# The sixteen identity products of a box convolution, issued as TensorE turns

## The chip, the cores and the metric

The kernel runs on one core of a Trainium2 chip. The metric is the device time of one execution in microseconds (us); the kernel before took 755.34 us, the median of three runs from 755.22 to 755.76.

## The reference, cut to what matters

The input is 32 images of 64 channels of 16 x 16 pixels. A convolution block, an attention block and a mixture-of-experts block follow one another.

```python
a = avg @ w1.T + b1; m = mx @ w2.T + b2
wt = softmax((m - a).reshape(b * c, 1, K, K), axis=1)      # one entry on that axis
y = conv(x.reshape(1, b * c, h, w), wt, padding=1, feature_group_count=b * c) + bias
return y + x                                               # x is _gn(x) of the caller
...
x = x + _L0_conv_ref(_gn(x), ...)
t = _to_tokens(x)                                          # pixels become rows, channels columns
t = t + _L1_attn_ref(_ln_t(t), ...)
t = t + _L1_ffn_ref(_ln_t(t), ...)                         # 8 experts, the best 2 of each token
```

The softmax runs over an axis of length one, so every filter weight is 1, and the convolution is the sum over a 3 x 3 box of the normalised image. What goes on to the attention is `x + gn(x) + bias + box(gn(x))`, turned so that tokens lie on partitions.

## The kernel before, in words

The 8192 tokens go through in eight groups of four images (`NG = 8`), 1024 tokens each. A group is loaded with (image, channel) pairs on the 128 partitions, twice (`s` = 0, 1), and the pixels in the free dimension. The engines follow five separate orders written out by hand, one per engine, and meet in semaphores; nothing reorders the work of an engine.

There are two parts. In the ramp (`ramp`, iterations 0 to 4) each iteration works on several groups at different stages: `a` in the convolution and the first normalisation, `b` in the bucket attention, `c` in the MLP, `d` in the router, `e` in the scatter of rows to the experts. From iteration 5 (`MIX`) to 9 the remaining groups' stages are mixed with bursts of expert tiles (`mixed_iteration`, `burst`), of 256 rows each; a long last burst of expert tiles and the final sums end the kernel.

The convolution of one group goes as follows. VectorE takes the channel statistics, GpSimd the power -0.5 (line 483), ScalarE writes the normalised image `xpad` (1027) and `xres = x + gn(x) + bias` (1033), VectorE adds three neighbours of each row into `hsum` (1321, 1322). TensorE then does the rest in `convolution(a, s)`: for each of four blocks of 128 pixels it multiplies four pieces with the identity and lets them accumulate in PSUM, the block of `xres` (line 658) and the rows of `hsum` at three heights (line 660). The image is the stationary operand and the identity the moving one, so the sum comes out turned, tokens on partitions. These are sixteen products in a group, eight for each `s`. ScalarE copies the PSUM bank into `tok` (1040), VectorE centres it (1325, 1326), GpSimd takes the power (`token_rstd`, 494), VectorE normalises (1344), and TensorE turns the result (`turn_n1`, 673).

In the ramp TensorE's order around it is: value products (`values`, 714), `convolution(a, 0)`, `turn_n2` (761), scores of pairs 0 and 1 (725), `places` (816 to 818), `convolution(a, 1)`, first MLP layer (`fc1`, 776), scores 2, turns of the probabilities (`turn_prob`, 737), scores 3, and so on to `attend` (751) and the second MLP layer (`fc2`, 786). In iterations 5 to 7 it is scores 2, `convolution(a, 0)`, scores 3, `convolution(a, 1)`, `turn_prob`. VectorE's `centre_scores` (1388, 1390) follows each score, and the next score into the same bank waits for it.

Elsewhere the kernel already turns tiles on TensorE with `turn = nc.tensor.transpose` (lines 673, 703, 737, 761, 796, 831, 896), each with the tile as stationary operand and the identity moving, each into a place of its own.

Of the kernel before, what the change touches and what calls it, by code (L numbers as in the profile page):

```python
# [72 lines left out]
def hybrid_block(nc, x, consts, smalls, weights, out):  # L73
    with ExitStack() as ctx:
        def sb(name, shape, dt=F32):
            return ctx.enter_context(nc.sbuf_tensor(name, shape, dt))
# [13 lines left out]
        def const_of(name, p=P):  # L90
            return const[0:p, CONST_AT[name][0]:CONST_AT[name][1]]
# [4 lines left out]
        ident = const_of("ident")  # L96
# [36 lines left out]
        hsum = sb("hsum", [P, 2, HH + 2, WW])  # L133
        xres = sb("xres", [P, 2, HH, WW])
# [495 lines left out]
        def _(pe):  # L630
            mm = nc.tensor.matmul
# [4 lines left out]
            for a in range(2):  # L636
                last = mm(bk12[:, 1, a:a + 1], fc1_n[0:C, a * P:(a + 1) * P], b2, start=True, stop=True)
# [12 lines left out]
            def convolution(a, s):  # L650
                pe.wait_ge(conv_ready, a + 1)
                pe.wait_ge(xres_ready, 2 * a + 2)
                if a >= MIX:
                    pe.wait_ge(ysum_ready, 2 * BURSTS[a, 0][1] - 2)
                for f in range(2):
                    o = t_ps[:, (2 * s + f) * P:(2 * s + f + 1) * P]
                    h0 = f * HH // 2
                    mm(o, xres[:, s, h0:h0 + 8, :], ident, start=True, stop=False)
                    for dy in range(3):
                        last = mm(o, hsum[:, s, h0 + dy:h0 + dy + 8, :], ident, start=False, stop=dy == 2)  # L660
                if s == 1:
                    last.then_inc(t_ready, 1)

# [249 lines left out]
            def iteration(i, a=None, b=None, c=None, d=None, e=None):  # L913
# [12 lines left out]
                run(b, keys)  # L926
                run(b, values)
                run(a, convolution, 0)
                run(c, turn_n2)
                run(b, scores, 0)  # L930
                run(b, scores, 1)
                run(d, places)
                run(a, convolution, 1)
                run(c, fc1, 0)
                run(b, scores, 2)
# [12 lines left out]
            def mixed_iteration(i, a=None, b=None, c=None, d=None):  # L948
# [48 lines left out]
                run(c, router)  # L997
                run(b, scores, 2)
                run(a, convolution, 0)
                run(b, scores, 3)  # L1000
                run(a, convolution, 1)
# [857 lines left out]
```

## Time and profile before

| what | value |
|---|---|
| median of three runs | 755.34 us |
| the runs | 755.22 to 755.76 us |
| span of the profiled execution | 755.4 us |
| TensorE matmul busy | 626.2 us (83%), 4582 instructions |
| VectorE busy | 476.8 us (63%) |
| GpSimd busy | 366.4 us (49%) |
| ScalarE busy | 362.7 us (48%) |
| matmuls of lines 658 and 660 | 64 and 192 |

The span reaches from the first instruction to the last of the one execution that was profiled. A busy share is a mean over stages that have different limits. The chain of waits is followed back from the last instruction to what released it, so it tells in each stage what sets the time. The granted clock of TensorE is given as a share of full speed: 1.00 stands for 2.4 GHz, 0.50 for 1.2 GHz.

### The profile page before, as it was taken

Reading aid. Unit: us, or ns where it says so; the run is one execution under the profiler, and the core shown is the slowest. Engines: PE = TensorE matmul, PEld = TensorE weight load, DVE = VectorE, ACT = ScalarE, POOL = GpSimd, SP = SyncE. Lnnn points to the kernel's source line nnn. Section 1 sums busy time; section 2 is a strip of 40 time slices with the busy share of each in tenths; the row PEclk is TensorE's granted clock in tenths of the full one; section 3 lists DMA queues with packets and bytes.
Section 4 is the critical chain, followed back from the end, with each engine's and each line's share of the span. In section 5 each row is a group of like instructions: output and inputs, shape, how many; then the busy total and the mean of one; then the engine's idle time right before and its main releaser. Section 6 shows DMA issues by size and latency. Waiting matters only on the chain.

```text
span 755.4 us, 14149 instructions
## 1 busy us (share of the span) xinstructions
PE 626.2 (83%) x4582; PEld 471.4 (62%) x4582; DVE 476.8 (63%) x1206; ACT 362.7 (48%) x710; POOL 366.4 (49%) x378
## 2 busy tenths in 40 slices
PE   1487788888489798799999999979987999999950
PEld 1466677777266675668657776657665677777730
DVE  2236677778427775577767877577666555555535
ACT  1133546456155454555557564655555554454520
POOL 2202232666802627764873548544755744334340
PEclk9759797969569899999999999999997999999985
DMA  2000000011133314242351516041632855555509
GB/s 77 14 15 1 14 1 16 19 43 61 39 122 103 109 44 125 101 148 92 109 152 47 171 43 201 26 130 59 180 101 88 235 168 161 155 164 162 163 8 332
DMA packets 46617, 75.50 MB, mean 100 GB/s; under 512 B 7488, under 2 KB 30048, under 8 KB 46544
## 3 DMA queue, kind: packets, MB, share of 16 engines
q1 hardware_dynamic: 35600, 57.67, 25.5%
q0 software_dynamic: 8640, 12.74, 5.0%
q10 hardware_dynamic: 2304, 4.20, 1.5%
q8 instruction: 37, 0.61, 0.3%
q14 instruction: 36, 0.29, 0.1%
HBM read 58.56 MB, written 16.47 MB: 99 GB/s over the span
## 4 chain that ended last, share of the span: by engine, by line
PE 49%; DVE 14%; POOL 14%; issue 13%; ACT 4%; DMA 4%; SPq 1%; POOLq 0%; ACTq 0%; DVEq 0%
PE bk L876 17%; PE bk L889 9%; POOL expert_rows L539 8%; PE bk L786 3%; DVE units L1558 3%; PE bk L660 3%; PE bk L751 2%; PE bk L725 2%; PE bk L831 2%; PE bk L681 2%; PE bk L776 2%; DMA srow<-expert_results 2%; POOL expert_results L547 2%; PE bk L896 1%; PE bk L714 1%
## 5 line engine op out<-in xcount | busy, mean ns | idle before, releaser
L876 PE MATMUL bk<-xs,wbuf 64*128 64x256 f32 x1704 | 209.7, 390 | 8.3 <-DVE units L1558 4.3
L547 POOL DMA_INDIRECT expert_results<-yout,xin x142 | 140.5, 990 | 138.2 <-DVE yout L1569 103.6
L1558 DVE TENSOR_TENSOR units<-bk,silu 128x512 f32<-128x512 f32 x213 | 143.9, 688 | 88.0 <-ACT silu L1135 87.2
L876 PEld LDWEIGHTS bk<-xs,wbuf 64*128 64x128 f32 x1704 | 161.4, 189 | 53.7 <-issue 26.3
L539 POOL DMA_INDIRECT expert_rows<-srow,pos x128 | 129.2, 1009 | 70.6 <-issue 35.6
L1135 ACT ACTIVATE silu<-bk 128x512 f32<-128x512 f32 x213 | 124.9, 596 | 76.5 <-PE bk L876 76.3
L889 PE MATMUL bk<-units,wbuf 128*64 128x256 f32 x852 | 108.6, 390 | 3.8 <-DVE ysum L1565 3.5
L889 PEld LDWEIGHTS bk<-units,wbuf 128*64 128x64 f32 x852 | 55.3, 137 | 39.3 <-issue 11.2
L1129 ACT ACTIVATE ysb<-bk 128x256 f32<-128x256 f32 x71 | 27.2, 383 | 85.5 <-PE bk L889 85.5
L494 POOL TENSOR_TENSOR rr<-vare,c_mhalf 128x16 f32<-128x16 f32 x8 | 23.5, 2935 | 77.5 <-DVE vare L1338 77.5
L725 PE MATMUL bk<-kblk,qt 65*128 65x256 f32 x128 | 34.6, 399 | 6.1 <-DVE ssub L1390 6.0
L751 PE MATMUL bk<-vblk,prob_t 128*128 128x144 f32 x256 | 38.5, 304 | 1.4 <-ACT prob_t L1082 1.4
L751 PEld LDWEIGHTS bk<-vblk,prob_t 128*128 128x128 f32 x256 | 34.7, 201 | 5.0 <-ACT prob_t L1082 4.9
L831 PE MATMUL bk<-const,xin 128*128 128x128 f32 x142 | 28.9, 297 | 8.6 <-ACT silu L1135 7.0
L1075 ACT ACTIVATE prob<-ssub 128x512 f32<-128x512 f32 x32 | 19.7, 626 | 31.2 <-DVE ssub L1390 31.2
L1124 ACT ACTIVATE xs<-bk 128x256 f32<-128x256 f32 x71 | 26.1, 380 | 16.7 <-PE bk L831 16.7
L660 PE MATMUL bk<-const,hsum 128*128 128x128 f32 x192 | 33.9, 326 | 0.0
L786 PEld LDWEIGHTS bk<-small,hid 128*128 128x128 f32 x256 | 31.0, 199 | 4.6 <-ACT hid L1098 4.3
L786 PE MATMUL bk<-small,hid 128*128 128x128 f32 (+1 forms) x256 | 31.8, 282 | 1.9 <-ACT hid L1098 1.9
L831 PEld LDWEIGHTS bk<-const,xin 128*128 128x128 f32 x142 | 15.5, 145 | 28.6 <-issue 26.0
L1388 DVE TENSOR_REDUCE smax<-bk 128x16 f32<-128x512 f32 x32 | 21.8, 682 | 16.3 <-PE bk L725 16.0
L660 PEld LDWEIGHTS bk<-const,hsum 128*128 128x128 f32 x192 | 31.5, 243 | 0.0
(192 smaller groups left out, 950.1 us busy)
## 6 DMA issues: line engine op xcount, KB each, us to landing
wbuf<-in_weights SPq DMA_DIRECT2D x71, 576.0 KB, 3.9
xin<-expert_rows SPq DMA_DIRECT2D x71, 130.0 KB, 3.5
expert_results<-yout,xin POOLq DMA_INDIRECT x142, 3.1
xg<-in_x SPq DMA_DIRECT2D x8, 256.0 KB, 2.8
expert_rows<-srow,pos POOLq DMA_INDIRECT x128, 2.4
srow<-expert_results SPq DMA_DIRECT2D x8, 256.0 KB, 5.3
srow<-expert_results ACTq DMA_DIRECT2D x8, 256.0 KB, 6.1
out<-hid ACTq DMA_DIRECT2D x8, 256.0 KB, 5.6
```

The source lines that it names most:

```text
L539: g.indirect_dma_start(rows[0:NE * REG, :], bass.IndirectOffsetOnAxis(ap=pos[:, d, k, j:j + 1], axis=0), srow[:, d % ROW_SLOTS, k, j, :], ...
L547: g.indirect_dma_start(results[:, :], bass.IndirectOffsetOnAxis(ap=xin[:, t % X_SLOTS, h, ROW - 1:ROW].bitcast(U32), axis=0), yout[:, t % ...
L660: last = mm(o, hsum[:, s, h0 + dy:h0 + dy + 8, :], ident, start=False, stop=dy == 2)
L725: last = mm(bk12[:, p % 2, bp * 256:(bp + 1) * 256], qt[:, j * P:(j + 1) * P], kblk[:, m, :, :].rearrange("c h m -> c (h m)"), start=True, ...
L751: last = mm(bk5[:, at:at + 2 * (C + HEADS)].rearrange("p (r c) -> p r c", r=2), prob_t[:, p % 2, 2 * bp + ch, :], vblk[:, m, ch, :].unsque ...
L786: last = mm(y_of(c)[:, j:j + n, :], hid[:, a, par, q * P:(q + 1) * P], fc2_s[:, a, :].unsqueeze(1).broadcast_to([P, n, C]), start=a == 0, ...
L831: last = turn(xt_of(t)[:, h * P:(h + 1) * P], xin[:, t % X_SLOTS, h, 0:2 * C], ident)
L876: last = mm(bank[:, ch * MT:(ch + 1) * MT], wbuf[part, t % W_SLOTS, at:at + P], xs[part, t % 2, :], start=True, stop=True)
L889: last = mm(y_bank(t)[ch * C:(ch + 1) * C, 0:MT], wbuf[:, t % W_SLOTS, at:at + C], units[:, t % 2, q, ch * MT:(ch + 1) * MT], start=q == 0 ...
L1129: f(ysb[:, t % 2, :], y_bank(t)[:, 0:MT], ACT.Copy).then_inc(ysb_ready, 1)
L1135: f(silu[:, q, :], h1_ps[q], ACT.Silu).then_inc(silu_ready, 1)
L1558: tt(units[:, t % 2, q, :], h3_ps[q], silu[:, q, :], ALU.mult).then_inc(unit_ready, 1)
```

## The change

The two matmul calls of `convolution` get one more argument each. Operands, order, the start and stop flags of the accumulation, the places in PSUM and the semaphores are as they were.

```diff
-                    mm(o, xres[:, s, h0:h0 + 8, :], ident, start=True, stop=False)
+                    mm(o, xres[:, s, h0:h0 + 8, :], ident, start=True, stop=False, is_transpose=True)
                     for dy in range(3):
-                        last = mm(o, hsum[:, s, h0 + dy:h0 + dy + 8, :], ident, start=False, stop=dy == 2)
+                        last = mm(o, hsum[:, s, h0 + dy:h0 + dy + 8, :], ident, start=False, stop=dy == 2, is_transpose=True)
```

## Rows read from the trace of the kernel before

**Rows 1.** The page: busy time, then the chain by engine and by line.

```profile
PE 626.2 (83%) x4582; PEld 471.4 (62%) x4582; DVE 476.8 (63%) x1206; ACT 362.7 (48%) x710; POOL 366.4 (49%) x378
...
PE 49%; DVE 14%; POOL 14%; issue 13%; ACT 4%; DMA 4%; SPq 1%; POOLq 0%; ACTq 0%; DVEq 0%
PE bk L876 17%; PE bk L889 9%; POOL expert_rows L539 8%; PE bk L786 3%; DVE units L1558 3%; PE bk L660 3%; PE bk L751 2%; PE bk L725 2%; PE bk L831 2%; PE bk L681 2%; PE bk L776 2%; DMA srow<-expert_results 2%; POOL expert_results L547 2%; PE bk L896 1%; PE bk L714 1%
```

**Rows 2.** Groups by line: operation, out<-in, shapes, count | busy us, mean ns | idle before.

```profile
L660 PE MATMUL bk<-const,hsum 128*128 128x128 f32 x192 | 33.9, 326 | 0.0
L737 PE MATMUL bk<-const,prob 128*128 128x128 f32 x128 | 18.6, 283 | 3.7 <-ACT prob L1075 3.7
L658 PE MATMUL bk<-const,xres 128*128 128x128 f32 x64 | 15.9, 339 | 4.6 <-DVE hsum L1322 4.6
```

**Rows 3.** The chain around group 0's convolution: start us, length us, what.

```profile
18.39 0.79 PE bk L658 x2
19.18 1.28 PE bk L660 x6
...
24.19 0.61 ACT tok L1040
```

**Rows 4.** The chain at two sets of eight existing turns.

```profile
511.17 1.71 PE bk L737 x8
...
516.50 0.87 PE bk L737 x8
```

**Rows 5.** The chain in iteration 1, and one step ahead of it.

```profile
36.34 3.79 PE bk L681 x16
...
50.03 0.43 PE bk L658 x2
...
53.38 0.88 PE bk L725 x4
...
57.02 0.66 DVE vblk L1380 x2
```

**Rows 6.** The chain in iteration 2, from the convolution to the second MLP layer.

```profile
84.14 0.43 PE bk L658 x2
...
87.50 0.44 PE bk L761 x4
...
89.66 0.22 PE bk L658 x2
...
98.60 3.53 PE bk L786 x32
```

**Rows 7.** Stretches: from:to, their length, busy us of five engines, PEclk, DMA share, GB/s.

```profile
83.90:87.20 3.30, 3.30 (x18) 3.30 (x17) 0.28 (x1) 1.12 (x5) 0.00 (x0) 0.50 0.23 79
87.40:90.70 3.30, 3.30 (x24) 3.09 (x23) 1.83 (x3) 0.41 (x1) 0.00 (x0) 1.00 0.00 0
...
295.60:298.90 3.30, 2.42 (x21) 1.79 (x17) 1.66 (x6) 2.17 (x5) 2.14 (x4) 1.00 0.53 95
299.00:302.30 3.30, 3.30 (x23) 2.40 (x24) 1.32 (x3) 1.41 (x2) 2.66 (x4) 1.00 0.98 303
...
510.60:513.90 3.30, 3.30 (x15) 2.87 (x14) 3.06 (x10) 1.23 (x2) 1.16 (x2) 0.50 0.48 160
514.00:517.30 3.30, 2.61 (x23) 2.39 (x21) 2.92 (x14) 1.44 (x3) 0.00 (x0) 1.00 0.00 0
```

**Rows 8.** TensorE's timeline in the third of those stretches.

```profile
296.07 0.60 PE L761 MATMUL bk<-const,n 128*128 128x128 f32 x4
...
297.03 1.06 PE L673 MATMUL bk<-const,n 128*65 128x128 f32 x8
```

**Rows 9.** Timelines of GpSimd and VectorE: idle time before, and its releaser, in brackets.

```profile
176.05 3.04 POOL L494 TENSOR_TENSOR rr<-vare,c_mhalf 128x16 f32<-128x16 f32 x1 [3.15 <-DVE vare L1338]
...
259.67 0.69 DVE L1388 TENSOR_REDUCE smax<-bk 128x16 f32<-128x512 f32 x1 [0.86 <-PE bk L725]
...
354.72 0.36 DVE L1395 RECIPROCAL rden<-bk 128x32 f32<-128x32 f32 x1 [0.50 <-PE bk L751]
```

## The prediction, made before the changed kernel ran

> **What bounds the kernel now.** I read the page first. TensorE is busy for 626.2 of 755.4 us and makes 49% of the chain that ended last; the convolution's line 660 alone has 3% of that chain, some 20 us [rows 1]. A busy share says nothing of one stage, so the groups by line came next, for what one product is: lines 658 and 660 have 64 and 192 matmuls, but the code makes 8 x 4 = 32 and 8 x 12 = 96 products, so each product is two instructions. The existing turns of line 737 are 8 x 4 x 4 = 128 and show 128: one instruction each, of the same 128*128 by 128x128 shape [rows 2]. Third, the chain of waits at the places where the convolution stands, for what each instruction costs and who waits. Group 0's lies wholly on the chain, between VectorE's row sums and ScalarE's copy into `tok` [rows 3]; in iterations 1 and 2 its first half does, and in iteration 2 the second half too [rows 5, 6]. Last, the granted clock of short stretches: in the ramp it stands at 0.50 (1.2 GHz) while the first half of the convolution runs and at 1.00 (2.4 GHz) right behind it [rows 7]. The reader is to see there that the piece of work that gets shorter is also the work after which the clock rose; iterations 2 and 3 and group 5 have the same pattern, the first of them is shown.
>
> **The change, part by part.** Nothing is moved: no queue, DMA, wait or semaphore differs. What goes is one instruction of each pair with its weight load: 256 matmuls become 128.
>
> *One instruction.* At the low clock six matmuls of line 660 take 1.28 us, 0.213 each [rows 3]; at full clock two of line 658 take 0.22, 0.11 each [rows 6]. Eight existing turns take 1.71 us at the low clock, 0.214 each, and 0.87 at full clock, 0.109 each [rows 4]. So a turn costs one of the two instructions, and a product halves: 0.43 to 0.21 us, or 0.22 to 0.11. No row shows a turn that adds onto PSUM. From above a product is bounded by what it costs now, from below by zero; the matmuls of line 660 add onto PSUM at 0.213, as fast as the turns that do not, so I take the turn's price.
>
> The Trainium skill (TensorE: Matmul & The Clock Gate, Terms, the entry on xbus) calls transpose mode four times faster for FP32. By it a product would fall to a quarter, the saving would be half as large again, and the time would be about 745.6, an estimate from that entry; the existing turns at half a product disagree.
>
> *Group 0.* From 18.39 to 24.19 are 5.80 us, mostly at the low clock [rows 3]. Sixteen turns at 0.214 take 3.42, with 0.06 to the copy 3.5. TensorE then idles until the normalised group comes back, so all of it is on the path: saved 2.3 us, whatever the clock does.
>
> *Group 1.* The first half runs from 50.03 to 53.38, 3.35 us; eight turns take 1.71, saved 1.64. Behind it come scores 0, 0.88 us at full clock [rows 5]. If the clock is not yet up, they take 1.76 and 0.76 is left. From there VectorE sets the pace: it ends the value blocks at 57.68 before it turns to `tok`, so the second half hides behind it [rows 5]. Bounds 0.7 and 1.6; I take 1.0, nearer to the low clock.
>
> *Groups 2 and 3.* TensorE is on the chain without a gap from 84.14 to 102.1 [rows 6]. The first half takes 3.36 us (84.14 to 87.50), saved 1.65; the second half, sixteen instructions at 0.11, saves 0.89. With the clock unchanged at each instruction that is 2.5 a group. But the clock rose at the end of the first half, and the turns end 1.65 us earlier. If it rises at the same distance from the convolution's start, 1.65 us of `turn_n2` and scores run at half speed, which lose 0.83: 1.7 is left. For each further 3.4 us (as long as the first half took) at the low clock another 1.7 us is lost: 0.0, then -1.7. Bounds -1.7 and 2.5; I take 1.2, nearer to the rise at the same distance.
>
> *Group 4.* Here GpSimd's scatter is on the chain, and TensorE counts only through the 3.15 us that GpSimd waits for VectorE's variance, which hangs on `tok` [rows 9]. Bounds 0 and 2.5; I take 0.5, as VectorE has scores of its own to do ahead of it.
>
> *Groups 5 to 7.* VectorE sets the pace around the scores. It waits 0.86 us for scores 3, queued behind the first half in group 5, and 0.50 us for `attend` in group 6, of which group 7 has the like [rows 9]. Bounds 0 and 1.9; I take 0.8.
>
> *What else hangs on the clock.* Line 681 took 3.79 us in one iteration at the low clock [rows 5], which at full clock is half. If some such stretch that was warm turns cold, up to 1.9 us go; I take -0.5, bounds -1.9 and 0.
>
> The sum is 2.3 + 1.0 + 2 x 1.2 + 0.5 + 0.8 - 0.5 = 6.5 us. The profiled span, 755.4, is the median within 0.1 us, so the sum comes off the median: 755.3 - 6.5 = 748.8. All gains at their best make 13.3 (742.0), all at their worst -2.3 (757.6).
>
> **Do turns hold and raise the clock?** The rises in the ramp follow convolution matmuls [rows 7], so it matters whether turns do the same. From 295.60 to 298.90 TensorE does little but turns: four of `turn_n2` and eight of `turn_n1`, beside two pairs of line 896 and the tail of a burst [rows 8]; the clock is 1.00 there and in the stretch behind it [rows 7]. In the stretch from 510.60 the clock is 0.50, eight turns fill 1.71 of 3.30 us [rows 4], and from 514.00 it is 1.00 [rows 7]. Both speak for turns that count as work.
>
> The Trainium skill (TensorE: Matmul & The Clock Gate, Part 4: PE-mode transpose) says the opposite, that the full clock does not engage for transpose mode because it is not counted as TensorE work in the same way. The trace speaks against it; it is the first rival.
>
> **Rivals.**
>
> 1. *Slower: turns do not raise the clock.* Then in iterations 2 and 3 the low clock lasts until `attend` is through. From 84.14 to 98.60 the kernel now needs 14.5 us [rows 6]; it would need 1.7 for the turns and twice the other 11.1 less 0.9, 20.4: 22.1, a loss of 7.6 a group. With 2 us for group 4 and the 3.0 saved in groups 0 and 1 that is 14.2 slower: 769.5. It decides against the change from the point where the low clock lasts some 7 us past the convolution's start. For it: every rise in the ramp of the kind shown follows the convolution. Against it: the two stretches above. 6%.
> 2. *The clock comes back late.* Turns count, but half as much of them is done, with scores of 65 rows between the two halves, and the rise comes one or two stretches later in both groups. Then groups 2 and 3 give 0 to -3.4, and with the small gains gone too the time is 754.5 to 757.5. For it: the first half was only just done when the clock rose [rows 6, 7]. 11%.
> 3. *The change does not do what it says*: a turn that accumulates is issued in two passes again, or costs twice a plain one. 755.3, no change. Against it: the existing turns. 5%.
> 4. *Everything on the chain is saved*, GpSimd's wait included: under 743. 3%.
>
> **How the numbers follow.** The forecast, 743 to 753.8 with 748.8 as its time, has 75%. What a measurement can tell from no change is 0.2%, 1.5 us. Faster by more than that are the forecast and rival 4: 78%. Within it are rival 3 and 8 of rival 2's 11: 13%. Slower are rival 1 and the rest of rival 2: 9%. The range from 743.5 to 756.5 takes in the forecast and nearly all of rivals 2 and 3; rivals 1 and 4 stay outside.
>
> **What would show it.** Lines 658 and 660 with 32 and 96 matmuls, and sixteen of them in group 0 within some 3.5 us, confirm the price of a turn; a product of 0.43 us at the low clock would refute it, one of 0.11 would bear out the skill's entry. The granted clock behind each convolution in the ramp tells the rivals apart: 1.00 within 3.4 us of its start is the forecast, 7 us rival 2, none before `attend` rival 1. The start of line 761 in iteration 2, now 87.50, should come 4 to 7 us earlier, and GpSimd's scatter behind the ramp 5 to 7. If that lead is there at 160 us and gone at 500, the mixed part has taken it back, and the sum was wrong to carry it through.

## The result and the profile after

The changed kernel takes 748.96 us (median; 746.02 to 750.21), the kernel before beside it 755.28 (753.66 to 755.76): a ratio of 0.9902, interval 0.988 to 0.9924, so 6.3 us faster. The profiled execution after has a span of 748.1 us and took 750.21, the slowest of its four. An execution's time lies 2.1 us above its span, so the profiled execution of before, with a span of 755.4, was some 2 us slower than the timed ones. The two traces are compared span with span: 7.3 us.

The page after, beside [rows 1]: busy time, the granted clock by slices, the chain by engine.

```profile
PE 616.1 (82%) x4454; PEld 456.7 (61%) x4454; DVE 476.8 (64%) x1206; ACT 362.4 (48%) x710; POOL 366.5 (49%) x378
...
PEclk9998797979579899899999999999997999999985
...
PE 46%; DVE 17%; POOL 14%; issue 13%; ACT 5%; DMA 3%; SPq 1%; POOLq 0%; ACTq 0%; DVEq 0%
```

There are 128 matmuls fewer, TensorE's share of the chain falls from 49 to 46% and VectorE's rises from 14 to 17%: part of what TensorE gave up, VectorE took over. The groups by line, beside [rows 2]:

```profile
L660 PE MATMUL bk<-const,hsum 128*128 128x128 f32 x96 | 20.2, 337 | 0.0
L658 PE MATMUL bk<-const,xres 128*128 128x128 f32 x32 | 10.9, 342 | 4.6 <-DVE hsum L1322 4.6
```

One instruction a product now, 96 and 32, as the turns of line 737 have in [rows 2]. (The means are of overlapping matmuls; what one costs is read from the chain.) The chain around group 0's convolution, beside [rows 3]:

```profile
18.34 0.47 PE bk L658
18.81 0.64 PE bk L660 x3
...
22.05 0.61 ACT tok L1040
```

Three turns take 0.64, 0.213 each, though they add onto PSUM: half of the product before. From 18.34 to 22.05, where `tok` starts, are 3.71 us instead of 5.80, and `tok` starts 2.14 earlier. In before most of the second half ran at full clock (six matmuls in 0.67), which is why the convolution has not quite halved.

To see where the rest came from, the table follows the start of the same instruction through both traces, up to the end of the span.

| Landmark | before | after | lead | this part | predicted |
|---|---|---|---|---|---|
| group 0: line 681 of iteration 1 | 36.34 | 34.20 | 2.14 | +2.14 | 2.3 |
| group 1: GpSimd's `rr` | 61.28 | 58.09 | 3.19 | +1.05 | 1.0 |
| then line 681 of iteration 2 | 71.46 | 68.96 | 2.50 | -0.69 | -0.5 (elsewhere on the clock) |
| group 2: `t_all` | 102.23 | 98.85 | 3.38 | +0.88 | 1.2 |
| group 3: `t_all` | 140.72 | 136.91 | 3.81 | +0.43 | 1.2 |
| group 4: GpSimd's `rr` | 176.05 | 170.32 | 5.73 | +1.92 | 0.5 |
| group 5: GpSimd's `rr` | 277.16 | 269.48 | 7.68 | +1.95 | 0.8 with groups 6 and 7 |
| groups 6, 7, bursts: end of the span | 755.4 | 748.1 | 7.3 | -0.4 | |

**Groups 2 and 3.** The granted clock around group 2's convolution, beside the first two of [rows 7]: from:to, length, busy us of PE, PEld, DVE, ACT, POOL, clock, DMA share, GB/s.

```profile
81.50:84.80 3.30, 3.30 (x15) 3.17 (x14) 0.19 (x1) 1.03 (x5) 0.00 (x0) 0.50 0.24 79
84.80:88.10 3.30, 2.38 (x17) 1.91 (x15) 2.57 (x4) 1.19 (x3) 0.00 (x0) 1.00 0.00 0
```

The clock still rises, 3.2 us after the first turn, so turns do not hold it down; that they count as much as the matmuls is shown by the kernel with each turn twice, below. The chain in the same place, beside [rows 6]:

```profile
81.64 0.21 PE bk L658
81.86 0.64 PE bk L660 x3
...
83.35 0.85 PE bk L761 x4
84.20 1.24 PE bk L725 x4
85.46 0.70 DVE smax L1388
...
87.45 0.59 ACT n2t L1092
88.08 1.13 PE bk L776 x4
```

Line 761 starts 4.15 us earlier (87.50 to 83.35), 1.65 of them this group's first half, as worked out. Line 761 and the first four matmuls of the scores, partly at the low clock now, take 2.09 instead of 1.31, which gives 0.78 back. After that the chain leaves TensorE: the second half of the convolution is no longer on it. VectorE reads the scores, ScalarE has the exponentials and `n2t` to do, and line 776 waits for `n2t`, in TensorE's timeline:

```profile
88.08 1.13 PE L776 MATMUL bk<-n2t,fc_s 64*128 64x512 f32 x4 [0.92 <-ACT n2t L1092]
```

The 0.89 us that the second half saves fall into that wait of 0.92. In before `n2t` was ready at 91.40, just ahead of line 776 at 91.45, as ScalarE's timeline there shows:

```profile
90.82 0.58 ACT L1092 ACTIVATE n2t<-bk 128x512 f32<-128x512 f32 x1
```

In group 3 the clock rises later, 4.1 us after the first turn, and the work behind the first half pays for it:

```profile
119.96 0.85 PE bk L761 x4
120.81 1.70 PE bk L725 x4
```

These two take 2.55 us; in before they took 1.31. So of the first half's 1.69 some 0.45 are left, and 0.43 is the lead that group 3 adds.

**Group 1.** The lead at `rr` is the one forecast: the first half takes 1.65 us less, and four scores behind it 1.47 instead of 0.88, as the clock rose at 50.7, in their midst. Then 0.69 is lost. The chain there, before and then after:

```profile
61.28 2.93 POOL rr L494
...
66.05 0.65 PE bk L673 x4
66.70 3.60 PE bk L751 x16
...
71.46 2.07 PE bk L681 x16
```

```profile
58.09 2.93 POOL rr L494
...
62.87 1.11 PE bk L673 x4
63.99 3.84 PE bk L751 x16
...
68.96 2.06 PE bk L681 x16
```

Four turns of line 673 take 1.11 instead of 0.65, and the matmuls of line 751 3.84 instead of 3.60: together the 0.7 that is lost. Line 681 takes the same in both. The stretches before and then after show why:

```profile
64.00:67.00 3.00, 1.61 (x12) 1.37 (x13) 2.52 (x3) 1.43 (x4) 1.71 (x3) 0.97 0.00 0
67.00:70.00 3.00, 3.00 (x14) 3.00 (x14) 0.00 (x0) 0.33 (x1) 1.01 (x1) 0.50 0.00 0
```

```profile
61.00:68.00 7.00, 6.20 (x27) 5.79 (x28) 2.52 (x3) 1.58 (x3) 2.54 (x3) 0.52 0.00 0
```

While GpSimd computes `rr`, TensorE has little to do in both kernels; the clock was low for 3.4 us behind that before, and is low for 6.8 after (60.9 to 67.7).

**Group 4.** VectorE's timeline, before and then after, with the idle time ahead of an instruction in brackets:

```profile
161.74 0.23 DVE L1473 TENSOR_TENSOR peq<-prest,pk 128x64 f32<-128x64 f32 x1
...
166.53 0.69 DVE L1388 TENSOR_REDUCE smax<-bk 128x16 f32<-128x512 f32 x1 [2.55 <-PE bk L725]
```

```profile
157.94 0.22 DVE L1473 TENSOR_TENSOR peq<-prest,pk 128x64 f32<-128x64 f32 x1
...
160.82 0.69 DVE L1388 TENSOR_REDUCE smax<-bk 128x16 f32<-128x512 f32 x1 [0.63 <-PE bk L725]
```

The lead grows from 3.80 us at the first of these two lines to 5.71 at the second. VectorE had waited 2.55 us for the first scores, which stand behind the convolution's first half in TensorE's order; it waits 0.63 now. GpSimd's wait of [rows 9] shrinks with it, from 3.15 to 1.23.

```profile
170.32 3.04 POOL L494 TENSOR_TENSOR rr<-vare,c_mhalf 128x16 f32<-128x16 f32 x1 [1.23 <-DVE vare L1338]
```

**Group 5.** VectorE's wait of 0.86 for scores 3 [rows 9] is gone, and so is most of a second one, for `attend` (line 751), before and then after:

```profile
264.76 0.36 DVE L1395 RECIPROCAL rden<-bk 128x32 f32<-128x32 f32 x1 [1.26 <-PE bk L751]
```

```profile
257.09 0.36 DVE L1395 RECIPROCAL rden<-bk 128x32 f32<-128x32 f32 x1 [0.20 <-PE bk L751]
```

The first half stands ahead of scores 3 in TensorE's order, the second half ahead of the turned probabilities that `attend` needs. The two waits give 0.86 and 1.06, the group's 1.9.

### The profile page after: what moved, and what is told of

Its sections match the earlier page's. It is cut to its first block, busy times and chain, and to the rows that moved or that the text cites. A ratio compares the mean times of both kernels' runs of the same rounds, so it can differ in the third digit from the quotient of the medians.

```text
span 748.1 us, 13893 instructions
## 1 busy us (share of the span) xinstructions
PE 616.1 (82%) x4454; PEld 456.7 (61%) x4454; DVE 476.8 (64%) x1206; ACT 362.4 (48%) x710; POOL 366.5 (49%) x378
## 4 chain that ended last, share of the span: by engine, by line
PE 46%; DVE 17%; POOL 14%; issue 13%; ACT 5%; DMA 3%; SPq 1%; POOLq 0%; ACTq 0%; DVEq 0%
PE bk L876 17%; PE bk L889 9%; POOL expert_rows L539 8%; PE bk L786 3%; DVE units L1558 3%; PE bk L831 2%; PE bk L681 2%; PE bk L751 2%; DMA srow<-expert_results 2%; PE bk L776 2%; DVE smax L1388 2%; POOL expert_results L547 2%; PE bk L896 1%; DVE ssub L1390 1%; PE bk L714 1%
## 5 line engine op out<-in xcount | busy, mean ns | idle before, releaser
L1135 ACT ACTIVATE silu<-bk 128x512 f32<-128x512 f32 x213 | 124.9, 596 | 77.2 <-PE bk L876 77.0
L889 PE MATMUL bk<-units,wbuf 128*64 128x256 f32 x852 | 110.2, 395 | 3.8 <-DVE ysum L1565 3.5
L725 PE MATMUL bk<-kblk,qt 65*128 65x256 f32 x128 | 36.7, 418 | 5.3 <-DVE ssub L1390 5.2
L725 PEld LDWEIGHTS bk<-kblk,qt 65*128 65x128 f32 x128 | 25.0, 215 | 11.5 <-DVE ssub L1390 6.5
L1563 DVE COPY ysum<-bk 128x128 f32<-128x128 f32 x71 | 20.0, 282 | 18.3 <-PE bk L896 17.9
L505 POOL TENSOR_TENSOR r<-vare,c_mhalf 128x8 f32<-128x8 f32 x8 | 13.3, 1668 | 31.9 <-DVE vare L1439 31.9
```

Of the source, the lines that this page charges most:

```text
L725: last = mm(bk12[:, p % 2, bp * 256:(bp + 1) * 256], qt[:, j * P:(j + 1) * P], kblk[:, m, :, :].rearrange("c h m -> c (h m)"), start=True, ...
L889: last = mm(y_bank(t)[ch * C:(ch + 1) * C, 0:MT], wbuf[:, t % W_SLOTS, at:at + C], units[:, t % 2, q, ch * MT:(ch + 1) * MT], start=q == 0 ...
L1135: f(silu[:, q, :], h1_ps[q], ACT.Silu).then_inc(silu_ready, 1)
```

## The experiments

The kernel before took 755.71, 756.69 and 755.95 us on the three chips of these runs; each ratio is to the one on its own chip. Theory: a turn costs one of two instructions and counts as work for the clock; gains come from the first half of each convolution, and where the clock rises and falls shifts them by a microsecond or two. Rival: turns do not count fully, and the clock costs part of the gain.

**The change again.** The changed kernel as it is.

> The changed kernel once more, on the same chip as the three below. Theory (a product costs one instruction instead of two, and turns raise the clock as matmuls do): 746 to 750.5 us, beside 753.5 to 756 for the kernel before, and a spread of some us between executions, as the profiled one and the others differ in mean granted clock (0.915 against 0.926). Rival (the gain was a lucky set of executions): 752 or more.

748.13 us (745.45 to 750.66), ratio 0.9898 (0.9872 to 0.9924). Its trace gives 2.10, 0.10, 0.83, 0.42, 1.90 and 1.94 us for groups 0 to 5: the table's parts, with group 1, its loss behind `rr` taken in, the least steady. The gain is there in a second set of executions.

**Each turn twice.** Every block's four turns are issued twice, the second set starting the sum anew, so a group has 32 turns where before has 32 instructions.

```
+                    for _ in range(2):
+                        (the four turns of the block)
```

> Every block's four turns are issued twice; the second set starts the accumulation anew, so TensorE has as many instructions as before, all of them turns. Theory (a turn costs what one of the two instructions cost and counts for the clock as a matmul does): the time before, 754 to 756.5, with the clock at 1.00 within 3.5 us of each convolution's start in the ramp. Rival (turns do not raise the clock): low until attend in iterations 2 and 3, 765 or more. Rival (turns in a row are cheaper than the instruction they replace): under 753.

755.74 us, ratio 1.0 (0.9985 to 1.0015). The chain in iteration 1, beside [rows 5]:

```profile
49.58 0.21 PE bk L659
49.79 0.64 PE bk L661 x3
...
52.88 0.88 PE bk L726 x4
```

The landmarks stand within 0.3 us of a constant 0.5 ahead of before up to 555 us, and the clock rises in the same places (52.6, 86.8, 124.3 against 53.2, 87.3, 124.9). A turn costs what one of the two instructions costs and counts for the clock as it does. The Trainium skill (TensorE: Matmul & The Clock Gate, Part 4: PE-mode transpose) has the full clock not engage for transpose mode; this run disagrees.

**The first half alone, the second half alone.**

```
-                    is_transpose=True
+                    is_transpose=s == 0      (first half; s == 1 for the second)
```

> Turns for the first half of each group's convolution alone (s = 0), two-instruction products for the second. Theory (behind group 0 the chain leaves TensorE with the first scores, so the first half carries nearly all): 1.1 in group 0, 0.4, 0.9 and 0.4 in groups 1 to 3, 1.9 in group 4, 1.3 in group 5, together 6.0: 749.3 us. Rival (both halves lie on the chain and carry alike): half of 6.3, 752.1.

> Turns for the second half alone (s = 1). Theory: 1.1 in group 0, 0.5 in group 5 and little else, together 1.5 to 2: 753.5 us. Rival (both halves carry alike): 752.1.

First half: 753.48 us (746.88 to 754.47), 0.9951 (0.9925 to 0.9976). Second half: 755.25 (751.99 to 758.46), 0.9992 (0.9971 to 1.0013). The first missed by 4.2 us and came nearer to the rival's 752.1, the second missed by 1.8. By the landmarks the parts gave, in us:

| kernel | group 0 | group 1 with its clock | 2 | 3 | 4 | 5 |
|---|---|---|---|---|---|---|
| first half | 0.57 | -1.42 | 0.90 | 0.43 | 1.92 | 1.03 |
| second half | 1.03 | 1.28 | 0.65 | 0.33 | 0.18 | 1.04 |
| both (the change) | 2.10 | 0.36 | 0.88 | 0.43 | 1.92 | 1.95 |

(Group 0 counts from `grstd`, just ahead of it.) Groups 2 and 3 of the change are those of the first half alone: the second half adds nothing there. The 0.65 and 0.33 of the kernel with the second half alone are the clock's and not the halving's, as its chain in group 2 shows:

```profile
82.21 0.43 PE bk L658 x2
...
84.92 0.44 PE bk L761 x4
```

The first half, still of two-instruction products, takes 2.71 us there and 3.36 in before, because the clock rose at 84.0, 1.8 us after its start (3.2 in before). Line 776 then waits 0.92 for `n2t` here too. Group 4's gain too is the first half's, and VectorE's first scores show it, in the kernel with the first half and then in the one with the second:

```profile
163.68 0.69 DVE L1388 TENSOR_REDUCE smax<-bk 128x16 f32<-128x512 f32 x1 [0.63 <-PE bk L725]
```

```profile
163.45 0.69 DVE L1388 TENSOR_REDUCE smax<-bk 128x16 f32<-128x512 f32 x1 [2.36 <-PE bk L725]
```

In group 5 each half gives 1.0 and both 1.9. What the first half's trace lost against its expectation is mostly group 1, -1.42 instead of 0.4. Its chain, and the clock:

```profile
49.00 0.21 PE bk L658
...
50.71 3.41 PE bk L725 x8
54.12 0.43 PE bk L658 x2
```

```profile
55.00:58.00 3.00, 3.00 (x16) 2.86 (x16) 1.26 (x4) 0.65 (x2) 0.00 (x0) 0.68 0.00 0
```

The clock rose at 56.9 only, 7.9 us after the first turn: all eight scores (3.41 us, against 0.88 for four in [rows 5]) and 13 of the 16 matmuls of the second half ran at the low clock. That is the forecast's second rival, in one group of one version. Two of its twelve executions took 746.88 and 747.15 at a mean clock of 0.91, the other ten, the traced one among them, 751.3 to 754.5 at 0.89 to 0.90; where the two gained is not on record. In the second-half version the opposite happened: the clock stayed at 1.00 from 53.3 to 77.2 and group 1 gained 1.67 behind `rr`. But the traced execution is one of the four fastest, 752.0 to 752.9 at 0.904; six took 756.2 to 758.5 at 0.895 to 0.898, and none of those was traced. The second half alone gives nothing in the median. So I could not have foreseen group 1 to better than 1.5 us.

**Turns in the ramp only.** `is_transpose=a < MIX`: groups 5 to 7 stay as before.

> Turns in groups 0 to 4 alone; groups 5 to 7 keep the two-instruction products. Theory (group 5 gives some 1.9 us, as the profiles with one half turned each showed 1.0 for it, and groups 6 and 7 nothing): 1.9 less than the full change gains, about 750.2 us. Rival (the mixed part gives what the prediction's 0.8 said): 749.

747.92 us (747.07 to 749.53), 0.9886 (0.9867 to 0.9904), 2.3 below the expectation. The part that it was to tell came out: group 5 gives 0.14, and VectorE waits for scores 3 as before ([rows 9] has 0.86):

```profile
252.54 0.69 DVE L1388 TENSOR_REDUCE smax<-bk 128x16 f32<-128x512 f32 x1 [0.82 <-PE bk L725]
```

But its lead behind the ramp was 7.0 us already, because group 1 gave 1.61 with the clock low for 3.4 us, not 6.8. Against the whole change the time shows no difference that these executions resolve; the 1.9 us of group 5 stand in the traces alone. The rival's 749 was missed too.

**Turns in idle places.** If turns count as work, turns thrown away where TensorE idles should hold the clock. They go into a PSUM buffer that is written afresh later. The listing is shortened: the lines ahead of the last run only in iterations that have the group whose work they stand in front of.

```
+            def keep_busy(n):
+                for _ in range(n):
+                    turn(bk12[:, 0, 0:P], ident, ident)
...
+                keep_busy(6)      # ahead of pair_variances
+                keep_busy(8)      # ahead of router
+                keep_busy(12)     # ahead of turn_pooled; 2 beside a router
+                keep_busy(4)      # ahead of keys
+                keep_busy(8)      # ahead of values; 2 beside a router
+                keep_busy({0: 32, 1: 12}.get(i, 0))   # ahead of turn_n1(a, 0)
```

> The changed kernel with turns of the identity thrown into a free part of PSUM where TensorE stands idle in the ramp: 32 ahead of the first group's turns, 12 ahead of the second's, and 2 to 12 ahead of the pair variances, the router, the turned bucket means, the keys and the values. Theory (turns hold and raise the clock, and what the change leaves on the table in the ramp is the low clock): the granted clock is 1.00 through most of 30 to 150 us, and lines 681, 714, 804, 658 and 660 in iterations 1 to 4 take half as long: 5 to 10 us faster than the full change, 738 to 744. Rival (turns do not count): the clock rises where it did, and the thrown-away turns, at 0.21 each, only delay the keys and values: 750 to 756. Rival (VectorE and ScalarE set the pace, the clock is hidden): the clock is up and the time stays at 747 to 750.

744.31 us (742.14 to 744.85), 0.9834 (0.9815 to 0.9852). The clock in one stretch, in the changed kernel and then with the idle turns:

```profile
100.00:120.00 20.00, 15.76 (x94) 12.32 (x94) 14.93 (x46) 10.05 (x27) 8.36 (x9) 0.72 0.05 14
```

```profile
100.00:120.00 20.00, 16.38 (x124) 12.85 (x123) 15.76 (x54) 9.89 (x26) 8.36 (x9) 1.00 0.06 15
```

The clock stays at 1.00 from 77.5 to 183.3. The time is 0.3 above the bounds expected, and below the 747 to 750 of the rival with a hidden clock.

**Twenty-four turns ahead of `turn_n2` in iteration 5**, and then both.

```
                     run(b, keys)
+                    keep_busy(24)
                     run(c, turn_n2)
```

> The changed kernel with 24 thrown-away turns in iteration 5 between the keys and turn_n2, where TensorE idles 5.6 us for VectorE and the clock is low. Theory: 24 x 0.214 = 5.1 us fit into the idle time, the clock is up when line 761 starts, and lines 761, 714, 776 and 786, 11 us at the low clock with waits for ScalarE between them, take some 3 us less: 745 to 746. Rival (turns do not count, or the waits for ScalarE hide it): 747.5 to 749.

> Both sets of thrown-away turns. Theory: the two savings add, 735 to 742. Rival (turns do not count): 750 to 757.

746.47 us (745.09 to 747.71), 0.9864 (0.9845 to 0.9883), a miss by half a microsecond, and by time alone not told apart from the change without these turns (0.9898, 0.9872 to 0.9924); both together 741.59 (740.42 to 746.99), 0.9824 (0.9798 to 0.9849), as expected. The chain with both in iteration 5, where lines 761 and 776 take 1.08 and 2.06 us in the changed kernel:

```profile
196.30 0.63 PE bk L765 x4
...
197.82 1.11 PE bk L780 x4
...
203.40 5.41 PE bk L790 x32
```

(The lines stand four lower in this file.) The first two are at full clock. Then TensorE waits 2 us for ScalarE's `hid`, the clock is low from 204.9 to 208.3, and the 32 of line 790 take 5.41.

**The same idle turns without the change.** Before's two-instruction products with all the idle turns.

> The kernel before, with its two-instruction products, and the same thrown-away turns as in the run with both sets. It tells what halving the products gives when the clock is up in both. Theory (both matter: at full clock a half of the convolution still costs 0.89 us more): 2.1 in group 0, 0.9, 0.9, 0.5 and 0.9 in groups 1 to 4, 1 in group 5, some 6 together: 747 to 749 us. Rival (the halving only mattered because the clock was low): 743 to 745, group 0 and little else.

746.58 us (745.31 to 748.36), 0.9882 (0.9856 to 0.9908): 0.4 below the theory's 747 to 749 and above the rival's 743 to 745. The idle turns alone are worth 9.4 us. The change on top of them is worth 5.0 by the two medians and 5.7 by each one's own before, so the two gains nearly add. But that total was met by luck: its parts came out another way. By the same landmarks the change on top of the idle turns gives, in us:

| group 0 | 1 | 2 | 3 | 4 | 5 | 6, 7 and the rest |
|---|---|---|---|---|---|---|
| 1.82 | 0.01 | 0.26 | 0.03 | -0.01 | 1.63 | 1.97 |

In groups 1 to 4, whose convolutions run at a clock of 1.00 in both kernels, the halving gives 0.3, not the 3.2 expected and not the 3.6 that it gave without idle turns: there the rival was right, and a steadier clock does what the halving did. The halving pays in group 0 and in group 5, whose first half runs at the low clock in both kernels (low to 246.8 and 245.8), and from there on; where the last 2.0 come from no run took apart.

**Tuned.** No turns ahead of `pair_variances` of group 1, 56 instead of 32 ahead of the first `turn_n1`, 16 between the layers of the MLP in iteration 5.

```
-                if b is not None:
+                if c is not None:
                     keep_busy(6)
...
-                keep_busy({0: 32, 1: 12}.get(i, 0))
+                keep_busy({0: 56, 1: 12}.get(i, 0))
...
+                    keep_busy(16)     # between fc1 and fc2, iteration 5
```

> The changed kernel with both sets of thrown-away turns, less the six ahead of group 1's pair variances (which started its GpSimd power 1.6 us later, as they ran at the low clock), with 56 in place of 32 ahead of the first group's turns, so that the clock is still up when lines 673, 681 and 688 start at 30 us, and with 16 in iteration 5 between the two MLP layers, where TensorE waits 2 us. Theory: line 681 of iteration 1 takes 2.1 instead of 3.8, line 786 of iteration 5 takes 3.5 instead of 5.3, GpSimd's power comes 1.6 earlier: some 4 us less than with both sets, 737 to 738.5. Rival (56 turns run at the low clock and delay the first group's turns): 740 to 745.

739.12 us (737.29 to 742.68), 0.9791 (0.976 to 0.9822), the fastest median of all, 0.6 above the bounds expected; its interval overlaps that of the run with both sets. One part missed, another came. TensorE's timeline and the chain there:

```profile
21.66 6.42 PE L652 MATMUL bk<-const 128*128 128x128 f32 x54
30.05 0.65 PE L677 MATMUL bk<-const,n 128*65 128x128 f32 x4 [1.96 <-DVE n L1361]
```

```profile
32.72 3.78 PE bk L685 x16
```

```profile
200.91 3.79 PE bk L790 x32
```

The view shows 54 of the 56 turns. They ended at 28.1, TensorE then idled 1.96, and from 32.6 the clock was low, so the rotation took 3.78 us as in [rows 5] instead of half. Line 790 went from 5.41 to 3.79.

## Why the prediction was right, and which steps failed

The time, 748.8 us, was met by 748.96, and the mechanism with it: a product halves, a turn counts as work, the clock comes back. But the terms for groups 2 and 3, group 4, and groups 5 to 7 were off, and that their errors cancelled is luck.

*One instruction, and group 0.* Right: 0.213 us a turn, 2.14 against 2.3. The first turn takes 0.47 on the chain, which I had counted at 0.214; the 0.79 of the first two matmuls in [rows 3], against 0.43 elsewhere, already showed it. The entry on xbus in the Trainium skill (TensorE: Matmul & The Clock Gate, Terms), by which a product would have fallen to a quarter, disagrees with 0.213 of 0.427.

*Group 1.* Right to 0.05 at `rr`; the -0.69 behind it is the "else on the clock" term, forecast at -0.5, with line 681 as the example; lines 673 and 751 paid it. The runs of each half (-1.42 and 1.28) show that this place is where executions differ most.

*Groups 2 and 3.* 0.88 and 0.43 against 1.2 each. In group 2 the first-half part was sized right: 1.65 less the clock's 0.83 was the argument, 1.65 less 0.78 was measured. In group 3 the clock took 1.24, as it rose 4.1 us after the first turn and not, as the forecast took it, at the distance it had in before (3.2). The step that failed in both is the second half's 0.89, counted in full on the ground that TensorE was on the chain without a gap in before. It was, but only just: in before ScalarE's `n2t`, behind VectorE's scores and the exponentials, ends at 91.40, and line 776 begins at 91.45. A shorter second half can only wait for it. I did not ask who is next late. That the first half alone gives 0.90 and 0.43 shows it.

*Group 4.* 1.92 against 0.5, the largest miss. I took GpSimd's wait to hang on `tok`, the second half's product, with VectorE busy ahead of it. VectorE was not busy: it waited 2.55 us for the first scores, which the first half holds up. One more row, VectorE's own idle time at 166.53, would have shown it.

*Groups 5 to 7.* Group 5 gave 1.95 alone, of 0.8 taken out of 0 to 1.9: the wait of 0.86 for scores 3 went, and 1.06 of the wait of 1.26 for `attend`, which I had not looked at (the run with the second half alone, 1.04). In group 6 the wait of 0.50 went too, but the lead had shrunk before it: from 8.07 us at line 786 (306.49 in before) to 6.48 at line 831 (328.24), where the clock was low for 3.4 us before (322.8 to 326.2) and is low for 6.8 after (313.5 to 320.3). By the end 0.4 was given back; the second trace of the same kernel has the same loss there but ends 0.3 ahead, so the sign of the rest is open. The clock's term belonged here too, and I had priced it for line 681 alone.

*Rival 1*, turns that do not raise the clock, is refuted by the rise at 84.8 and by the kernel with each turn twice. *Rival 2*, the clock that comes late, did not happen in the profiled change (2.8, 3.2 and 4.1 us after the first turn in groups 1 to 3, the last past the 3.4 forecast) but did in group 1 of the first half alone. *Rival 3* fell with the row of 0.64 for three turns. *Rival 4* did not come: groups 1 to 3 gave 1.67 of the 6.6 that its bounds had.

*The base.* I set the span equal to the median; the profiled execution was 2 us slower than the timed ones. The span moved by 7.3, the medians by 6.3 in one set and 7.6 in the other: the sum of 6.5 lies between, so this did not show.

*What would show it.* Line 761 came 4.15 earlier, within the 4 to 7 forecast, and GpSimd's `rr` behind the ramp 5.73, within 5 to 7. At 506.63 us the lead is 6.68: it was not taken back to below the ramp's, though 1.4 of its highest, 8.07, was gone.

## What to carry to other kernels

Before a gain on a chain is counted in full, look for the engine that is next late at each place: here ScalarE was ready only 0.05 us before TensorE needed it, and took the whole second half, and VectorE's own idle time held 1.9 us of which the sum had counted 0.5. A product of FP32 tiles of 128 x 128 with the identity can be issued as a turn, here at half the price (0.213 instead of 0.427 us), also when it adds onto PSUM. Where TensorE idles on a chain that then runs at the low clock, turns thrown away in the idle time may be worth more than the work saved: 9.4 us here without the change, 16.8 together with it. Part of the two is the same gain: with the clock held up, halving the products gave 0.3 us in groups 1 to 4 instead of 3.6.

## What the runs showed of the hardware

Turns thrown away held the clock at 1.00 for 105.8 us (77.5 to 183.3) where it was low three times in the changed kernel (74.6 to 84.8, 108.7 to 122.3, 146.2 to 159.9); in the kernel with both sets the same turns let it fall once, from 143.4 to 146.8. They have a price: with the six ahead of group 1's variances, run at the low clock, `grstd` lost 1.3 us of the lead that line 681 had just before it; without them, in the tuned kernel, it lost nothing.

The same program differs by 5 to 8 us between executions: 745.45 to 750.66 for the change, 746.88 to 754.47 for its first half, with mean clocks of 0.899 to 0.928 and 0.89 to 0.91. The mean clock does not order them alone: the change's lowest, 0.899, took 747.12. The distance from a convolution's first turn to the rise went from 1.6 us (ramp only, group 1) to 7.9 (first half, group 1), between kernels; the two traces of the changed kernel agree within 0.3 us (2.8 and 3.1, 3.2 and 3.2, 4.1 and 4.1 in groups 1 to 3). What sets it stays open; no run took it apart. The Trainium skill (TensorE: Matmul & The Clock Gate, Part 1: The HAM clock gate) calls the moment of the rise variable from run to run. The two traces of one kernel do not show that; the spread of its mean clocks is in keeping with it.

A lesson in reading: the page after begins PEclk with 9998, though three turns take 0.64 us there, the low clock's price. The first record of the clock in that trace is the rise at 50.7, and the view shows full speed ahead of it. Where no change has been recorded yet, the durations tell the clock.
